# Scattered expert results, a GRU cell in column halves and a new order in the slot attention, with the new slots on GpSimd

### Which function is being tuned?

```python
for _ in range(3):                                   # slots: 56 x 128, P: 1500 x 128 per batch
    sn = rmsnorm(slots, slot_norm_w)
    q_proj = sn @ Wq.T
    scores = jnp.einsum('bkd,bmd->bkm', q_proj, k_proj) * SCALE
    attn = jax.nn.softmax(scores, axis=-2)           # over the slots
    attn = attn / (jnp.sum(attn, axis=-1, keepdims=True) + EPS)
    updates = jnp.einsum('bkm,bmd->bkd', attn, v_proj)
    slots = gru_cell(updates, slots, ...)            # r, z = sigmoid; n = tanh(xn + r*hn); (1-z)*n + z*slots
...
pos = jnp.take_along_axis(cumsum(one_hot) - 1, flat_e)   # place of a token in its expert
valid = pos < C                                          # C = 68
xe = zeros(E, C, D).at[flat_e, pos].add(x_rep)
he = gelu(einsum('ecd,edf->ecf', xe, w1) + b1)
ye = einsum('ecf,efd->ecd', he, w2) + b2
y_flat = ye[flat_e, min(pos, C - 1)] * valid
y = (y_flat.reshape(T, K, D) * w).sum(axis=1)
out = x + tanh(g_ffn[1]) * y
```

### Which lines change?

The result rows are no longer stored in order and gathered by token. Each token row in the scratch carries a 129th value, its place in the output, and after each group of experts the rows go by indirect DMA (17 in all, one for 128 slots) straight to their places; four plain DMAs load them back by token. The scratches are cleared by SP during the slot attention. The bias of a group of results is added one expert later than before, and the last groups have 2 experts. In the slot attention the matmuls of the cell and the queries are split at weight column 64, the order in a unit is another on all engines, and the new slots are computed on POOL with four instructions (in place of three on DVE), the last cell of a pair with six (in place of four). The diff, cut to its core:

```diff
+RESULTS = (4, 8, 12, 16, 20, 24, 28, 30, 32)
...
+        xrow = folded[:, 0:TOP1 * NT * ROW].rearrange("p (k n d) -> p k n d", k=TOP1, n=NT)
+        ysr = folded[:, TOP1 * NT * ROW:TOP1 * NT * ROW + SLOTS].rearrange("p (n d) -> p n d", n=ST)
+        rtok = xln[:, :].rearrange("p (n d) -> p n d", n=NT)
...
+                if g:
+                    sp.wait_ge(z_pad, 2)
+                    rows = xe_dram[0:SLOTS, :].rearrange("(p n) d -> p n d", p=128)
+                    sp.dma_start(rows[:, :, 0:D], zero.unsqueeze(1).to_broadcast([128, ST, D])).then_inc(st_zero, 16)
+                    sp.dma_start(rows[:, :, D:ROW], nowhere.unsqueeze(2), allow_slow_non_contiguous=True).then_inc(st_zero, 16)
+                    sp.dma_start(ys_dram[0:TOP1 * T, :].rearrange("(p n) d -> p n d", p=128),
+                                 zero.unsqueeze(1).to_broadcast([128, TOP1 * NT, D])).then_inc(st_zero, 16)
...
-            for c in range(YC):
-                sp.wait_ge(yt_ev, c + 1)
-                j0, j1 = 4 * c, min(4 * c + 4, ST)
-                sp.dma_start(ys_dram[j0 * 128:j1 * 128, :].rearrange("(n p) d -> p n d", p=128), ysr[:, j0:j1, :]).then_inc(st_ys, 16)
+            sp.wait_ge(st_ys, 16 * ST)
+            for half_, (j0, j1) in enumerate(((0, 4), (4, NT))):
+                for k in range(TOP1):
+                    r0 = k * T
+                    sp.dma_start(yg[:, k, j0:j1, :], ys_dram[r0 + j0 * 128:r0 + j1 * 128, :].rearrange("(n p) d -> p n d", p=128)).then_inc(ld_yg[half_], 16)
...
+            def slots_new(v_, p, dst):
+
+                gp.wait_ge(gru_n, v_ + 1)
+                gp.tensor_tensor(dn, slots_x[:, p, :], nt, ALU.subtract).then_inc(gru_new, 1)
+                gp.tensor_scalar(zt, zt, 0.5, 0.5, ALU.mult, ALU.add).then_inc(gru_new, 1)
+                gp.wait_ge(gru_new, v_ * 3 + 2)
+                gp.tensor_tensor(dn, zt, dn, ALU.mult).then_inc(gru_new, 1)
+                gp.wait_ge(gru_new, v_ * 3 + 3)
+                return gp.tensor_tensor(dst, dn, nt, ALU.add)
+
+            def finish(v_, g, p):
+
+                n = g * TWO + p
+                gp.wait_ge(x_new, 4 + n)
+                slots_new(v_, p, dn).then_inc(gru_last, 1)
+                gp.wait_ge(gru_last, 2 * n + 1)
+                gp.tensor_tensor(dn, dn, gates[:, 1:2].to_broadcast([128, QS]), ALU.mult).then_inc(gru_last, 1)
+                gp.wait_ge(gru_last, 2 * n + 2)
+                gp.tensor_tensor(xT[:, pair(g, p)], dn, xT[:, pair(g, p)], ALU.add).then_inc(x_new, 1)
...
+            gp.tensor_scalar(xrow[:, :, :, D], trash[:, :, :], float(-TRASH), None, ALU.add).then_inc(y_row, 1)
+            gp.wait_ge(y_row, 1)
+            gp.wait_ge(st_zero, 48)
             gp.wait_ge(tok_ev, 4)
+            gp.wait_ge(slot_ok, 1)
             for k in range(TOP1):
                 for j in range(NT):
                     gp.indirect_dma_start(xe_dram, bass.IndirectOffsetOnAxis(ap=sidx[:, k, j:j + 1].bitcast(U32), axis=0),
-                                          xtok[:, j, :], None).then_inc(st_xe, 16)
-            gp.wait_ge(st_ys, 16 * YC)
-            for j in range(NT):
-                for k in range(TOP1):
-                    gp.indirect_dma_start(yg[:, k, j * 128:(j + 1) * 128], None, ys_dram,
-                                          bass.IndirectOffsetOnAxis(ap=gidx[:, k, j:j + 1].bitcast(U32), axis=0)).then_inc(ld_yg[j // 2], 16)
+                                          xrow[:, k, j, :], None).then_inc(st_xe, 16)
+            gp.wait_ge(y_row, 2)
+            for g in range(len(RESULTS)):
+                gp.wait_ge(yt_ev, g + 1)
+                for j in range(*slot_tiles(g)):
+                    gp.indirect_dma_start(ys_dram, bass.IndirectOffsetOnAxis(ap=yidx[:, j:j + 1].bitcast(U32), axis=0),
+                                          ysr[:, j, :], None).then_inc(st_ys, 16)
...
+            def gates_of(v, old_slots):
 
                 act.wait_ge(gate_mm, v + 1)
+                if old_slots:
+                    act.wait_ge(*old_slots)
...
+            for part in range(2):
+                v.wait_ge(ld_xe[part], 16)
+            v.tensor_copy(yidx[:, :], xe[:, :, D]).then_inc(y_row, 1)
+
+            def results(g):
+                e0, e1 = (RESULTS[g - 1] if g else 0), RESULTS[g]
+                v.wait_ge(ye_mm, e1)
+                v.tensor_tensor(ysT[:, e0 * CAP:e1 * CAP].rearrange("p (c n) -> p c n", n=CAP),
+                                ps[:, 2 + g % 2, 0:(e1 - e0) * CAP].rearrange("p (c n) -> p c n", n=CAP),
+                                bcast(b2T[:, e0:e1], CAP), ALU.add).then_inc(ye_ok, 1)
...
-                if e % 4 == 3:
-                    g = e // 4
-                    v.wait_ge(ye_mm, e + 1)
-                    v.tensor_tensor(ysT[:, 4 * g * CAP:4 * (g + 1) * CAP].rearrange("p (c n) -> p c n", c=4),
-                                    ps[:, 2 + g % 2, 0:4 * CAP].rearrange("p (c n) -> p c n", c=4),
-                                    bcast(b2T[:, 4 * g:4 * g + 4], CAP), ALU.add).then_inc(ye_ok, 1)
-
-            v.wait_ge(st_xe, 16 * TOP1 * NT)
+                if e - 1 in RESULTS:
+                    results(RESULTS.index(e - 1))
+            results(len(RESULTS) - 1)
...
+                if (g, c) != (0, 0) and (c == 0 or renews(g, c - 1)):
+                    queries(v_ + 1, (c + 1) % TWO, 6 + c % 2)
+                if cell_runs(g, c):
+                    update(v_ - 1, 6 + (c + 1) % 2)
+                maxima_ahead(3)
+                sums_ahead(1)
+                maxima_ahead(4)
+                sums_ahead(2)
+                sums_ahead(3)
+                if cell_runs(g, c):
+                    gru_inputs(v_ - 1)
+                maxima_ahead(5)
+                sums_ahead(4)
+                maxima_ahead(6)
+                if renews(g, c):
+                    slot_norm(v_ + 2, c % 2)
+                if cell_runs(g, c):
+                    gru_candidate(v_ - 1)
...
+            def by_columns(out, w, x, start=True, stop=True, **more):
+
+                for r0, r1 in ((0, COL), (COL, w.shape[1])):
+                    mm = pe.matmul(out[r0:r1], w[:, r0:r1], x, start=start, stop=stop, **more)
+                return mm
...
-                pe.matmul(ps[:, 1, 0:QS], UnN, pair_rows, start=True, stop=True)
+                by_columns(ps[:, 1, 0:QS], UnN, pair_rows)
                 for gate in range(2):
-                    pe.matmul(ps[:, 0, gate * QS:(gate + 1) * QS], whh[:, gate * D:(gate + 1) * D],
-                              slots_x[:, p, :], start=(gate == 0), stop=False, skip_group_check=True)
-                pe.matmul(ps[:, 1, QS:2 * QS], whh[:, 2 * D:3 * D], slots_x[:, p, :], start=True, stop=True).then_inc(ut_mm, 1)
+                    by_columns(ps[:, 0, gate * QS:(gate + 1) * QS], whh[:, gate * D:(gate + 1) * D],
+                               slots_x[:, p, :], start=(gate == 0), stop=False, skip_group_check=True)
+                by_columns(ps[:, 1, QS:2 * QS], whh[:, 2 * D:3 * D], slots_x[:, p, :]).then_inc(ut_mm, 1)
...
-                pe.matmul(ps[:QS, bank, 0:256], slots_x[:, p, :],
-                          GI[:, :, :].rearrange("p a d -> p (a d)"), start=True, stop=True).then_inc(q_proj, 1)
+                by_columns(ps[:, bank, 0:256], slots_x[:, p, :], GI[:, :, :].rearrange("p a d -> p (a d)")).then_inc(q_proj, 1)
...
+                scores_ahead(3)
+                scores_ahead(4)
+                scores_ahead(5)
+                if cell_runs(g, c):
+                    gru_start(v_ - 1, (c - 1) % TWO)
+                update(g, c % TWO, v_, 0, 6 + c % 2)
+                if renews(g, c):
+                    slot_proj(v_ + 2, (c + 2) % TWO, 6 + (c + 1) % 2)
+                scores_ahead(6)
+                if cell_runs(g, c):
+                    gru_gates(v_ - 1)
+                update(g, c % TWO, v_, 1, 6 + c % 2)
+                if renews(g, c):
+                    queries(v_ + 2, 6 + (c + 1) % 2)
```

More of the change, by code:

```diff
@@ L176, in build_program @@
         trash = sb("trash", [128, TOP1, NT])
-        hT = [sb(f"hT{k}", [128, FC * CAP + WIDE - CAP]) for k in range(2)] + [xln[:, 0:FC * CAP + WIDE - CAP]]
+        hT = [sb(f"hT{k}", [128, FC * CAP + WIDE - CAP]) for k in range(2)] + [xT[:, 0:FC * CAP + WIDE - CAP]]
         hx1 = sb("hx1", [128, FC, CAP])
@@ L290, in build_program @@
         st_ys = sem("st_ys")
-        ld_yg = [sem(f"ld_yg{j}") for j in range((NT + 1) // 2)]
+        ld_yg = [sem(f"ld_yg{j}") for j in range(2)]
         st_out = sem("st_out")
@@ L690, in weigh, with first_slots @@
                 gp.tensor_tensor(shares_of(p, a, h), shares_of(p, a, h), bcast(rs[:, a, c], S), ALU.mult).then_inc(a_att, 1)
+            def slots_new(v_, p, dst):
[14 more added lines that the diff above has]
+                gp.tensor_tensor(xT[:, pair(g, p)], dn, xT[:, pair(g, p)], ALU.add).then_inc(x_new, 1)
+            def first_slots(g, p):
+                gp.tensor_copy(slots_x[:, p, :], xln[:, pair(g, p)]).then_inc(sl_ok, 1)
```

(133 more changed lines are left out.)

82 lines of the change are left out of this document (24 added, 58 removed).

### What does the profiler show before the change?

One profiled execution on the slowest core, in us unless ns is written; L12 is line 12 of the kernel. 1 busy time (PEld: TensorE's weight loads), 2 busy tenths in 40 slices (PEclk: granted clock), 3 DMA queues, 4 the chain that ended last, 5 costly groups with the idle time before them and its releaser, 6 DMA issues.

```text
span 652.9 us, 16640 instructions
## 1 busy us (share of the span) xinstructions
PE 513.2 (79%) x5784; PEld 387.2 (59%) x5784; DVE 380.6 (58%) x1148; ACT 326.9 (50%) x953; POOL 220.9 (34%) x410
## 2 busy tenths in 40 slices
PE   3877877787887996999999998999999570198930
PEld 2622234454743544888888887888888440188820
DVE  0589845566345444778787887778787543022212
ACT  2565834444121213887878786878778230033210
POOL 8285722225100001344444444343444104300025
PEclk9998979999757998999999999999999865599975
DMA  9995643443099926000000999300000593300112
GB/s 287 236 232 144 165 157 101 115 115 93 13 253 228 207 53 257 3 2 3 3 0 8 256 226 201 71 2 3 0 0 2 217 429 154 98 3 18 35 38 68
DMA packets 46843, 73.39 MB, mean 112 GB/s; under 512 B 4613, under 2 KB 40374, under 8 KB 45638
## 3 DMA queue, kind: packets, MB, share of 16 engines
q1 hardware_dynamic: 42588, 59.93, 36.5%
q0 software_dynamic: 1472, 8.72, 3.7%
q10 hardware_dynamic: 2730, 4.03, 2.0%
HBM read 69.06 MB, written 3.60 MB: 111 GB/s over the span
## 4 chain that ended last, share of the span: by engine, by line
PE 48%; DVE 19%; ACT 12%; issue 6%; DMA 6%; POOL 6%; ACTq 1%; POOLq 1%; DVEq 0%; SPq 0%
PE ps L1546 9%; ACT work L838 7%; PE ps L1560 5%; PE ps L1483 4%; PE ps L1686 3%; PE ps L1673 3%; PE ps L1517 2%; DVE ps L1169 2%; DMA region<-in_ctx_blk 2%; POOL xe_scratch L725 2%; PE ps L1591 2%; DVE sumsq L963 2%; PE ps L1363 2%; POOL early_w L730 2%; PE ps L1391 2%
## 5 line engine op out<-in xcount | busy, mean ns | idle before, releaser
L838 ACT ACTIVATE work<-ps,nb,rkey 125x56 f32<-125x56 f32 x576 | 176.6, 406 | 52.1 <-DVE nb L1172 49.8
L1546 PE MATMUL ps<-work,region 128*64 128x96 f32 (+1 forms) x2304 | 116.6, 252 | 7.4 <-ACT work L838 3.4
L1546 PEld LDWEIGHTS ps<-work,region 128*64 128x64 f32 (+1 forms) x2304 | 99.6, 137 | 19.0 <-ACT work L838 9.2
L1560 PE MATMUL ps<-region,work 125*64 125x129 f32 x1152 | 72.5, 273 | 4.3 <-POOL work L690 3.1
L690 POOL TENSOR_TENSOR work<-work,rs 125x336 f32<-125x336 f32 x96 | 72.1, 751 | 7.5
L1560 PEld LDWEIGHTS ps<-region,work 125*64 125x64 f32 x1152 | 64.1, 136 | 5.1 <-POOL work L690 3.6
L688 POOL TENSOR_TENSOR rs<-rs,rkey 125x6 f32<-125x6 f32 x96 | 19.4, 202 | 124.0 <-DVE rs L1184 124.0
L1169 DVE TENSOR_REDUCE ps<-ps 125x6 f32<-125x336 f32 x96 | 49.0, 510 | 19.4 <-PE ps L1546 19.0
L1180 DVE TENSOR_REDUCE sm<-work 125x6 f32<-125x336 f32 x96 | 47.4, 494 | 1.2 <-ACT work L838 0.6
L730 POOL DMA_INDIRECT early_w<-ys_scratch,gidx x14 | 13.3, 952 | 71.0 <-DMA ys_scratch<-folded 67.1
L1391 PE MATMUL ps<-xln,folded 128*128 128x448 f32 x64 | 29.9, 592 | 9.3 <-ACT region L765 9.3
(11 more groups left out here) (303 smaller groups left out, 1022.2 us busy)
## 6 DMA issues: line engine op xcount, KB each, us to landing
region<-in_w SPq DMA_DIRECT2D x6, 2048.0 KB, 18.0
region<-in_ctxT SPq DMA_DIRECT2D x16, 750.0 KB
early_w<-in_ctx SPq DMA_DIRECT2D x16, 672.0 KB
region<-in_ctx SPq DMA_DIRECT2D x16, 672.0 KB
work<-in_ctxT_blk SPq DMA_DIRECT2D x22, 187.5 KB
early_w<-in_w POOLq DMA_DIRECT2D x1, 4096.0 KB, 13.0
region<-in_ctx_blk ACTq DMA_DIRECT2D x11, 187.5 KB
early_w<-in_ctx_blk ACTq DMA_DIRECT2D x10, 187.5 KB
```

Of the source, the lines that this page charges most:

```text
L838: i = act.activation(shares_of(p, a, h)[:, c, :], ps[:CP, 2 + 2 * a + h, c * S:(c + 1) * S], ACT.Exp, bias=nb[:, a, q:q + 1], scale=rkey[: ...
L1546: mm = pe.matmul(ps[r0:r1, 2 + 2 * a + h, c * S:c * S + WIDE], keysT[:, s, c0 + r0:c0 + r1], qT[:, p, a * S:a * S + WIDE], start=True, sto ...
L1560: mm = pe.matmul(ps[i * COL:(i + 1) * COL, bank, 0:KW], A[:CP, p % 2, i, h, c * S:c * S + COL], keys[:, 2 * p + i, h * CH + c, :], start=( ...
```

### How fast was the old version?

| what | us |
|---|---|
| time, median of 3 (lowest to highest) | 652.84 (652.32 to 652.9) |
| time of the profiled execution | 654.67 |
| span of the profiled execution | 652.9 |
| PE, DVE, ACT, POOL busy | 513.2, 380.6, 326.9, 220.9 |
| slot attention, 300 to 480 us (180 us): PE, DVE, ACT, POOL busy | 171.37, 142.46, 142.46, 78.67 |
| the same stretch, granted PE clock | 1.00 |
| two units there: starts of L1572 on the chain | 309.60, 319.97 |
| last result matmuls (L1686) | 623.67 to 625.66 |
| transposes L1695, ACT copy L900, store of the rows after it | 0.67, 0.59, 2.11 |
| load of the expert rows after the scatter | 4.08 |
| gathers L730 on POOL | 630.27 to 646.3, mean 0.95 each |

### What was predicted before the run?

The prediction took PE to bound the slot attention, with ScalarE the next limit. From 652.8 us it took 13 (attention), 7 (experts) and 11 (tail), and added 2 for costs: 624 us, range 612 to 638.

### Faster or slower?

Run time went down by 5.3%.

| what | before | after |
|---|---|---|
| time, median of the runs (lowest to highest), 4 runs each | 652.87 (652.32 to 656.73) | 625.29 (614.74 to 628.32) |
| ratio, 95% interval | | 0.947 (0.9342 to 0.9599) |
| time and span of the profiled execution | 654.67, 652.9 | 623.4, 621.5 |
| PE, DVE, ACT, POOL busy | 513.2, 380.6, 326.9, 220.9 | 489.3, 356.6, 323.8, 263.9 |

The kernel is faster by 5.3%. Two of the four runs after count as disturbed (over 1.5% above the fastest); the ratio leaves them out. Run again beside the experiments, the changed kernel took 619.04 us (615.11 to 622.31), the kernel before 655.04.

A forecast was written before the change was run, and what follows sets the result against it.

The forecast's parts named there:

- PE sets the pace of the slot attention, so shorter PE work shortens the unit.: Slot attention: PE, busy 171.37 of 180 us, was taken as the limit of a 10.4 us unit.
- The halves save 0.65 us of PE a unit.: Slot attention: full-width records save about 0.2 us, the projection 0.15, two or three width switches 0.3; 0.65 a unit.
- 24 units of a gain of 0.65, cut to 13 us because ScalarE becomes the next limit.: Slot attention: 15 us over 24 units, counted as 13 with ScalarE, busy 142.46 of 180 us, as next limit.
- VectorE's loss of 1 us a unit to GpSimd brings nothing, as neither was the limit.: Slot attention: about 1 us of work a unit moves from VectorE to GpSimd; no gain counted, neither being the limit.
- One expert later, the bias no longer stops PE, 7 us.: Experts: PE's 1.3 us standstill once in four experts mostly goes; seven times about 1 us, 7 us saved.
- The end saves 11 us.: Tail: two scatters (2.3), landing (about 2.2) and load (4.08 at most) replace store, 14 gathers and landing; sums plus 1.
- The cell on GpSimd and the routing cost 1 us each.: Counted against the gains: the last cell on GpSimd, plus 1 us, and the longer routing end, plus 1 us.

### Why the time was right, though steps behind it were wrong

The forecast was 624 us, within 612 to 638; measured were 625.3, and 619.0 in the second set. In the slot attention, the largest term, the time was right by luck: the mechanism there was another one, and two errors made up for each other. The main cause of the outcome: the slot attention gave 16 us, the end of the kernel 11.4 and the experts 5.1, against 1.8 us lost on the way from the attention to the experts. In the attention the gain came only because two changes met. With the cell's matmuls in halves alone, the kernel before took 657.57 us against 655.04, nothing gained; with the new order and full-width matmuls the changed kernel's unit was 10.16 us against 10.53 before; with both it was 9.06.

**"PE sets the pace of the slot attention, so shorter PE work shortens the unit."** This step failed. It was read from PE's busy time, 171.37 of 180 us. With the matmuls in halves and nothing else changed, PE was busy 45.58 of 54 us and the unit stayed at 10.53 us. The old order has a ring of waits through the programs of VectorE and ScalarE and a power on GpSimd that comes back after 10.36 us; PE's full-width work was 10.16 us, just under it. Two limits so close look like one in the shares of busy time. The changed order took the ring down (moving one waiting instruction of VectorE behind the maxima, with the halves in place, took the unit from 10.53 to 9.82 us), the halves took PE's work down to 8.9 us, and neither had a gain of more than 0.4 us a unit without the other. The chain of waits of before had the ring in it: ScalarE's exponentials, VectorE's maxima and candidate took turns with PE's scores. On the matmul's busy time the Trainium skill, Perfetto Trace Analysis, section Identifying the Most-Contended Engine, says that it is no good measure of the distance to the roofline and names the busy share of weight loads as one of the better ones; here weight loads were busy 46.05 of 54 us (85%) in the kernel before and 50.09 (93%) after. But in the changed order with full-width matmuls, where PE was busy all the time, they were busy 47.49 (88%): by this share too, PE before the change was near its full load, and the ring does not show in it.

**"The halves save 0.65 us of PE a unit."** Mis-sized: they save about 1.2 us, from 10.16 us (full width, new order, PE busy throughout) to 8.9 and 9.0 (halves, either order). The cell's own records went as forecast, 0.095 us a pair against 0.10 estimated. So did the projection, 0.43 us against 0.61 where nothing keeps it waiting, with 0.15 counted. What was left out is the other side of each switch: 24 records of scores right after full-width matmuls fell from 1.14 to 1.17 us to 0.99 to 1.02, and three of the four such runs in a unit of the old order stand there. The Trainium skill, TensorEngine Tiling (Array Packing), section Key Properties, says that a change of the tiling mode drains the engine; the scores' rows agree, as the same instructions got some 0.15 us shorter once their neighbours had their mode.

**"24 units of a gain of 0.65, cut to 13 us because ScalarE becomes the next limit."** The sum was near, 16.1 measured, by luck. The unit gained 1.47 us, which over 22 units would be 32 us. 11.4 of it were given back in the passage to the second group of batches (five units went from 53.73 to 57.78 us), which the forecast didn't have. After the change these five units are 12.5 us longer than five others. With the second group's key loads cut to a twelfth they took 50.07 us, so 7.7 us of the 12.5 come with the loads: PE stood still for 7.5 us inside runs of matmuls, where its program has no wait, and for 1.2 us for keys; why it stops there stays open. The rest, 4.8, is the finish of a pair and the copy of the first slots on GpSimd, for which PE waited four times 1.3 us with the few keys. Two traces of the same kernel differ by 2.4 us in this passage, so the 11.4 is no exact figure. Another 3.4 us went at the last unit, where the old order had only 6.30 us; with the new slots back on VectorE that unit took 10.30 us, so GpSimd is not the cause. ScalarE was busy 48.04 of 54 us after; no run here shows it as the limit.

**"VectorE's loss of 1 us a unit to GpSimd brings nothing, as neither was the limit."** That it brings little is right: with the same instructions back on VectorE the changed kernel took 621.3 us against 619.0, and a unit 9.34 against 9.06. The reason given was not: VectorE's program, though not its share of busy time, was part of the ring that held the old order.

**"One expert later, the bias no longer stops PE, 7 us."** The gap is gone, but the term was too large: the experts took 49.84 us in place of 54.98, 5.1 less. What could be gained was PE's idle time there, seven waits of 5.4 us in all before and none after, or 0.8 us each.

**"The end saves 11 us."** 11.4: 27.2 us from the last result to the end became 15.8. One term was too small: the 14 sums stand in a row behind the load, 4.6 us, where only 0.7 us of them stood behind the last gather; plus 1 had been allowed for it. Shorter than allowed were the two last scatters with their landing (3.5 us against 4.5), and the load (3.25 against 4.08).

**"The cell on GpSimd and the routing cost 1 us each."** 0.5 and 1.3.

Shown by runs: the ring as the limit of the old order, that one instruction of VectorE moved takes 0.71 us off it, PE's work with full width and with halves, the share of the loads in the passage. Read from the traces only: the experts, the end, the last unit. Not shown: how the loads stop PE, what else in the new order took the unit down to 9.06 us, and what holds it there.

### What carries over to other kernels?

An engine busy 95% of the time may still not be the limit: look for a chain that comes back after one period, and compare its length with that engine's work in a period, as both have to fall for the time to fall. In an in-order engine an instruction that waits for another engine belongs behind the work that others wait for; moving one such instruction took 12 us off, once PE had room. And when a loop gets shorter, look at the places that do not shrink with it: the passage with its loads took 55 to 58 us whether a unit elsewhere took 9.06 or 10.53, and so gave a third of the gain back. There, read in the trace which stops are waits for data and which stand in the middle of work.

### What did the hardware show that was not expected?

While the DMA engines were busy with the key loads (98.6% of 350 to 412 us), PE stood still up to 2.94 us between two matmuls of one run, with no wait in its program, and at the same three places in both traces of the changed kernel. With the loads cut to a twelfth it did not stop there at all. The cause was not tested.

Scores in 64-column halves took 1.14 to 1.17 us for 24 records right after full-width matmuls, and 0.99 to 1.02 us when all were halves, at a granted clock of 1.00 in both.

VectorE's candidate instruction (128 x 112, both inputs in SBUF) took 542 ns on average before and 378 ns after, while the next one, with an input in PSUM, took 271 ns in both. Its text is the same in both, its place among the other engines' work is not. Why was not tested.

The spread of the times is larger after (614.7 to 628.3 us) than before. In the traces of the changed kernel's variants the first update came between 267.8 and 275.0 us, though next to nothing that differs between them stands ahead of it; the two traces of the changed kernel itself had it at 275.48 and 275.53, and differed by 1.0 us from there to the end. So up to 7.7 us can arise ahead of the slot attention; no trace was taken of the shortest and longest executions, and what makes them so stays open.
